# Second group norm ahead of the gates, z2 statistics inside the first norm, fewer statistics instructions per mixed slot

### Which function is being tuned?

```python
x = x + L0(group_norm(x))       # 4x4 windows, shifted; a 16x16 linear map in each window; shifted back
x = x + L1(group_norm(x), z2, z3)
def L1(z1, z2, z3, ...):        # channels last, 256 x 256 pixels, 64 channels
    a, b_, c = ln(z1), ln(z2), ln(z3)
    z12 = lin(a) * sigmoid(lin(a)); z13 = lin(a) * sigmoid(lin(a))
    p2  = lin(b_) * sigmoid(lin(b_)); p3 = lin(c) * sigmoid(lin(c))
    z = einsum('bikc,bkjc->bijc', p2, z12) + einsum('bikc,bjkc->bjic', p3, z13)
    return elu(sigmoid(lin(a)) * lin(ln(z)))
```

### What was edited?

- Chunk 4 of z2 gets its statistics in the gaps of the first group norm, so chunks 5, 6 and 7 take the places of 4, 5 and 6 between the mixing slots; the gates' stretch has no z2 statistics left.
- The last two z2 chunks are scaled by GpSimd and no longer by VectorE.
- Of a slot's 16 pixels a half-slot of 8 is now measured by two instructions of two pixels and one of four; the pixels measured together share one tuple pair, and their squares are split with a zero entry and a copied mean. The tuples come in another order, so the factors of Z12 and Z13 are read through other views.
- The second group norm's chain starts ahead of the first gate; the reciprocals are taken in three pieces and not four, ahead of the gates of units 19 to 21 instead of 21 to 24.
- The two buffers of turned x1 are swapped, so its first two units can be turned during the last gates.

```diff
--- before.py
+++ after.py
@@ -215,7 +215,7 @@
         lin = [mz.take(UNIT * TILE) for _ in range(2)]
         NPX = WB * ROWWIN
         mu, t_a, t_b = (Z[:, n * NPX:(n + 1) * NPX] for n in range(3))
-        zT = [Z[:, n * ROWWIN // 2 * TILE:(n + 1) * ROWWIN // 2 * TILE] for n in range(2)]
+        zT = [Z[:, n * ROWWIN // 2 * TILE:(n + 1) * ROWWIN // 2 * TILE] for n in (1, 0)]
 
         ua, ub = Arena(A), Arena(B)
         up_x = [S[0], S[2], ua.take(QPX), ua.take(QPX)]
@@ -278,7 +278,8 @@
 
         MIX_WB = [3, 2, 0, 1]
 
-        MIX_STATS = {CHUNKS_SET // 2: 13, CHUNKS_SET // 2 + 1: 22, CHUNKS_SET // 2 + 2: MIXSLOTS - 1}
+        GN_STATS = CHUNKS_SET // 2
+        MIX_STATS = {GN_STATS + 1: 13, GN_STATS + 2: 22, GN_STATS + 3: MIXSLOTS - 1}
 
         BY_DVE = [UNITS_SET + e for e in (6, 7)]
 
@@ -297,7 +298,7 @@
 
         def by_pool(unit):
 
-            return set_of(unit) in (P2, Z12) and unit not in BY_DVE and chunk_of(unit) not in (last_p2 - 1, last_p2)
+            return set_of(unit) in (P2, Z12) and unit not in BY_DVE
 
         def shifts(unit):
 
@@ -342,8 +343,8 @@
             if s == P3:
                 return view(of_3, (n * CHUNK_UNITS + u) * UNIT * 2, [[1, 2 * UNIT], [0, C]])
             if s == Z12:
-                return view(of_x, (n * CHUNK_UNITS + u) * UNIT * 2, [[1, 2 * UNIT], [0, C]])
-            return view(of_x, (n * CHUNK_UNITS + u) * 2, [[ROWWIN, WB // 2], [WB // 2 * ROWWIN, 2], [0, C]])
+                return view(of_x, (n * CHUNK_UNITS + u) * UNIT * 2, [[1, UNIT], [UNIT, 2], [0, C]])
+            return view(of_x, n * 2 * UNIT + u, [[ROWWIN, WB // 2], [WB // 2 * ROWWIN, 2], [0, C]])
 
         def p2_out(unit):
 
@@ -355,7 +356,7 @@
 
         def shaped(unit):
 
-            return unit_ap(unit, [[TILE, UNIT], [C, 2], [1, C]] if set_of(unit) == Z13 else [[C, 2 * UNIT], [1, C]])
+            return unit_ap(unit, [[TILE, UNIT], [C, 2], [1, C]] if set_of(unit) in (Z12, Z13) else [[C, 2 * UNIT], [1, C]])
 
 
         def group_ap(g):
@@ -629,18 +630,17 @@
                         turn(half + m - MIXSLOTS + 2)
 
                 for u in range(half, UNITS_SET):
-                    if u + 2 < UNITS_SET:
-                        turn(u + 2)
+                    turn(u + 2)
                     if u < half + 2:
 
                         pe.wait_ge(x1_r, MIXSLOTS - 1 + u - half)
                     project(u)
                     if u == half:
                         group_mean(gq[:, 0:WB], 3 * WB, 4)
-                    if u == half + 2:
+                    if u == half + 1:
                         group_mean(gq[:, 0:WB], 4 * WB, 5)
 
-                for e in range(8):
+                for e in range(2, 8):
                     turn(UNITS_SET + e)
                 for wb in range(WB // 2):
                     for e in range(8):
@@ -767,6 +767,7 @@
                         root(3)
                 act.wait_ge(gn_var, 1)
                 act.activation(gq[:, 2 * WB:3 * WB], gq[:, 2 * WB:3 * WB], ACT.Sqrt).then_inc(gn_root, 1)
+                root(GN_STATS)
 
                 act.wait_ge(bias_r, 1)
                 for m in range(MIXSLOTS):
@@ -797,14 +798,12 @@
                         copy_turned(half + m - MIXSLOTS + 2)
 
                 for u in range(half, UNITS_SET):
-                    sigmoid(u)
-                    if u == half + 3:
-                        root(last_p2)
+                    if u == half + 2:
                         act.wait_ge(gn_var, 2)
                         act.activation(t_a, t_b, ACT.Sqrt).then_inc(gn_root, 1)
-                    if u + 2 < UNITS_SET:
-                        copy_turned(u + 2)
-                for e in range(8):
+                    sigmoid(u)
+                    copy_turned(u + 2)
+                for e in range(2, 8):
                     copy_turned(UNITS_SET + e)
                 for wb in range(WB // 2):
                     for e in range(8):
@@ -869,9 +868,9 @@
                     at = (wb * 8 + k % PER_WB * 2 + piece % 2) * 6
                     dve.bn_stats(x_tuples[:, at:at + 6], xr[k][:, piece * BANK:(piece + 1) * BANK]).then_inc(x_bn, 1)
 
-                def pair_stats(t, px, src, at):
-
-                    return dve.bn_stats(t[:, 3 * px:3 * px + 6], view(src, at, [[1, C], [C, 2]]))
+                def pair_stats(t, px, src, at, step=C, n=2):
+
+                    return dve.bn_stats(t[:, 3 * px:3 * px + 6], view(src, at, [[1, C], [step, n]]))
 
                 def p_stats(n, quarters=range(4)):
 
@@ -995,14 +994,17 @@
                 ins.then_inc(gn_in, 1)
 
                 dve.wait_ge(gn_in, 1)
+                p_stats(GN_STATS, [0, 1])
                 dve.wait_ge(gn_mm, 1)
                 link(dve.tensor_copy(gm, bank[small_bank][:, 0:WB]))
                 link(dve.tensor_tensor(q, view(x_mv, 0, [[2, WB]]), gm, ALU.subtract))
                 link(dve.tensor_tensor(q, q, q, ALU.mult))
                 dve.tensor_tensor(q, q, view(x_mv, 1, [[2, WB]]), ALU.add).then_inc(gn_in, 1)
                 rs, sm = gq[:, 2 * WB:3 * WB], gq[:, WB:2 * WB]
+                p_stats(GN_STATS, [2])
                 dve.wait_ge(gn_mm, 2)
                 dve.tensor_scalar(rs, bank[small_bank][:, WB:2 * WB], EPS, None, ALU.add).then_inc(gn_var, 1)
+                p_stats(GN_STATS, [3])
                 dve.wait_ge(gn_root, 1)
                 link(dve.reciprocal(rs, rs))
                 dve.tensor_tensor(sm, rs, gm, ALU.mult).then_inc(gn_in, 1)
@@ -1016,13 +1018,20 @@
                 dve.tensor_scalar(bias_x, bank[small_bank][:, 2 * WB:3 * WB], -1.0, fcb, ALU.mult, ALU.add).then_inc(bias_r, 1)
 
 
+                others = view(m_tuples, 3 * (WB // 2 * ROWWIN + SLOT_H - 2), [[3 * SLOT_H, WB // 2 * ROWWIN // SLOT_H], [3, 2]])
+                dve.memset(view(others, 2, others.ap[1:]), 0.0)
                 for m in range(MIXSLOTS):
                     k, part = MIX_ORDER[m // 2], m % 2
                     dve.wait_ge(mixed, m + 1)
-                    for r in range(0, 2 * SLOT_H, 2):
-                        px = (k // PER_WB + r // SLOT_H * WB // 2) * ROWWIN + k % PER_WB * MIX_H + part * SLOT_H + r % SLOT_H
-                        ins = pair_stats(m_tuples, px, ps, (2 + 2 * (m % 3)) * BANK + r * C)
+                    for b in range(2):
+                        px = (k // PER_WB + b * WB // 2) * ROWWIN + k % PER_WB * MIX_H + part * SLOT_H
+                        at = (2 + 2 * (m % 3) + b) * BANK
+                        for n, r in enumerate((0, 4, 1, 5)[:2 if b else 4]):
+                            pair_stats(m_tuples, px + 2 * n, ps, at + r * C, 2 * C)
+                    ins = pair_stats(m_tuples, px + SLOT_H // 2, ps, at + C, 2 * C, SLOT_H // 2)
                     ins.then_inc(m_bn, 1)
+                    if m == 1:
+                        p_norm_of(GN_STATS)
                     for n, last in MIX_STATS.items():
                         if last - 4 < m <= last:
                             p_stats(n, [m - last + 3])
@@ -1034,16 +1043,15 @@
                 all_h = [[1, WB], [0, ROWWIN]]
                 s1 = gq[:, 5 * WB:6 * WB]
                 m_means, m_squares = view(m_tuples, 1, of_tuples), view(m_tuples, 2, of_tuples)
+                link(dve.tensor_copy(view(others, 1, others.ap[1:]), view(others, 1 - 3 * 2, others.ap[1:])))
                 link(dve.tensor_tensor(view(mu, 0, of_wb), m_means, view(bias_x, 0, all_h), ALU.add))
                 link(dve.tensor_reduce(s1, view(mu, 0, of_wb), AXIS.X, ALU.add))
                 dve.tensor_scalar(gq[:, 0:WB], s1, 1.0 / ROWWIN, None, ALU.mult).then_inc(gn_in, 1)
-                p_norm_of(last_p2 - 1)
+                p_norm_of(last_p2)
 
                 dve.wait_ge(st_A, 32 * len(X_A))
                 for u in range(half, UNITS_SET):
-                    if u < half + 4:
-                        p_stats(last_p2, [u - half])
-                    if u == half + 1:
+                    if u == half:
                         dve.wait_ge(gn_mm, 4)
                         link(dve.tensor_copy(gm, bank[small_bank][:, 3 * WB:4 * WB]))
                         link(dve.tensor_tensor(view(t_a, 0, of_wb), view(mu, 0, of_wb), view(gm, 0, all_h), ALU.subtract))
@@ -1052,25 +1060,22 @@
                                                       ALU.mult, ALU.add))
                         link(dve.tensor_reduce(s1, view(t_a, 0, of_wb), AXIS.X, ALU.add))
                         dve.tensor_scalar(gq[:, 0:WB], s1, 1.0 / ROWWIN, None, ALU.mult).then_inc(gn_in, 1)
-                    if u == half + 3:
+                    if u == half + 2:
 
                         dve.wait_ge(gn_mm, 5)
                         link(dve.tensor_scalar(s1, bank[small_bank][:, 4 * WB:5 * WB], EPS, EPS, ALU.add, ALU.mult))
                         dve.scalar_tensor_tensor(view(t_b, 0, of_wb), m_squares, 1.0 / C, view(s1, 0, all_h),
                                                  ALU.mult, ALU.add).then_inc(gn_var, 1)
-                    if u == half + 4:
```

(16 more changed lines are left out.)

### What did one profiled run look like?

One profiled execution on the slowest core, in us unless ns is written; L12 is line 12 of the kernel. 1 busy time (PEld: TensorE's weight loads), 2 busy tenths in 40 slices (PEclk: granted clock), 3 DMA queues, 4 the chain that ended last, 5 costly groups with the idle time before them and its releaser, 6 DMA issues.

```text
span 498.7 us, 9695 instructions; the slowest of 8 cores (484.8 to 498.7 us)
## 1 busy us (share of the span) xinstructions
PE 413.3 (83%) x3472; PEld 323.1 (65%) x3472; DVE 374.1 (75%) x981; ACT 276.1 (55%) x574; POOL 265.3 (53%) x238
## 2 busy tenths in 40 slices
PE   0786564998987878699889899999999998991993
PEld 0365454433333767587667899788888887991892
DVE  2987885788999878388777540489988984799595
ACT  1056462374766475477667633666666664234594
POOL 0699492000633338978988000376878740850397
PEclk9999786798999799799989899999999998997797
DMA  8969993199997444269995100344454405506935
GB/s 225 332 222 286 340 336 129 44 258 354 296 322 247 165 168 171 85 213 305 328 334 193 64 1 1 123 142 162 171 170 170 155 17 114 143 2 163 257 131 207
DMA packets 48599, 94.13 MB, mean 189 GB/s; under 512 B 18724, under 2 KB 35494, under 8 KB 40872
## 3 DMA queue, kind: packets, MB, share of 16 engines
q1 hardware_dynamic: 27304, 72.54, 44.6%
q10 hardware_dynamic: 21248, 20.97, 13.4%
HBM read 68.34 MB, written 25.17 MB: 187 GB/s over the span
## 4 chain that ended last, share of the span: by engine, by line
PE 47%; DVE 14%; POOL 13%; DMA 12%; ACT 7%; issue 4%; ACTq 1%; SPq 1%; POOLq 0%; DVEq 0%
PE ps L556 14%; PE ps L540 10%; PE ps L581 7%; DMA arena<-x 7%; PE ps L571 6%; DVE arena L874 6%; PE ps L626 5%; DMA arena<-z 4%; POOL arena L470 4%; POOL arena L467 4%; POOL arena L491 3%; POOL arena L519 2%; ACT arena L782 2%; DMA arena<-matrices 2%; ACT arena L779 2%
## 5 line engine op out<-in xcount | busy, mean ns | idle before, releaser
L467 POOL TENSOR_TENSOR arena<-arena 128x512 f32<-128x512 f32 x126 | 146.2, 1177 | 177.5 <-DVE arena L892 100.1
L556 PE MATMUL ps<-arena 64*128 64x128 f32 x1536 | 116.4, 294 | 1.7 <-ACT arena L711 1.1
L540 PE MATMUL ps<-arena 128*128 128x128 f32 x512 | 88.6, 301 | 26.2 <-ACT arena L711 15.7
L556 PEld LDWEIGHTS ps<-arena 64*128 64x128 f32 x1536 | 98.2, 196 | 18.7 <-issue 16.2
L719 ACT ACTIVATE arena<-ps 128x512 f32<-128x512 f32 x96 | 57.4, 598 | 70.2 <-PE ps L556 55.2
L937 DVE TENSOR_TENSOR arena<-ps,arena 128x512 f32<-128x512 f32 x80 | 55.0, 688 | 46.8 <-ACT arena L719 45.8
L540 PEld LDWEIGHTS ps<-arena 128*128 128x128 f32 x512 | 58.5, 149 | 47.3 <-issue 25.8
L711 ACT ACTIVATE arena<-ps 128x512 f32<-128x512 f32 x128 | 75.8, 595 | 9.2 <-PE ps L540 9.0
L626 PE MATMUL ps<-arena 128*128 128x512 f32 x128 | 62.8, 636 | 5.5 <-ACT arena L782 5.5
L922 DVE TENSOR_TENSOR arena<-arena 128x512 f32<-128x512 f32 x74 | 65.2, 891 | 0.1
L874 DVE BATCH_NORM_STATS2 arena<-arena 128x6 f32<-128x128 f32 x256 | 54.0, 280 | 11.9 <-DMA arena<-z 11.9
(11 more groups left out here) (113 smaller groups left out, 398.6 us busy)
## 6 DMA issues: line engine op xcount, KB each, us to landing
arena<-z SPq DMA_DIRECT2D x24, 1024.0 KB, 6.9
arena<-x SPq DMA_DIRECT2D x16, 1024.0 KB, 20.7
x_cols<-arena ACTq DMA_DIRECT2D x16, 512.0 KB, 4.6
x_rows<-arena ACTq DMA_DIRECT2D x16, 512.0 KB, 6.4
arena<-x_cols SPq DMA_DIRECT2D x8, 1024.0 KB, 7.6
arena<-x_rows SPq DMA_DIRECT2D x8, 1024.0 KB, 5.2
sg_d<-arena ACTq DMA_DIRECT2D x16, 256.0 KB, 7.3
arena<-x_cols SPq DMA_DIRECT2D x16, 256.0 KB, 6.3
```

The costliest lines, as they stand in the source:

```text
L467: pool.tensor_tensor(x, x, factor_ap(unit, shift_p, shift_3, shift_x), ALU.add).then_inc(shifted, 1)
L540: ins = pe.transpose(bank[unit % 2][:, t * P:(t + 1) * P], x[:, t * TILE:(t + 1) * TILE], ident)
L556: ins = pe.matmul(o, x, w, start=True, stop=True)
```

### What were the times without the change?

| what | value |
|---|---|
| time, median of 3 runs | 501.46 us (500.09 to 501.79) |
| profiled execution: time, span | 500.51 us, 498.7 us |
| VectorE busy, share of the span | 374.1 us, 75% |
| TensorE busy | 413.3 us, 83% |
| first group norm's chain | 80.4 to 87.5 us |
| mixing, 88 to 163 us | VectorE busy 66.25 of 75 us, TensorE 66.15 us |
| 163 to 188 us (first gates of the second half) | VectorE 19.59, GpSimd 8.43 of 25 us |
| 188 to 206 us (last gates) | VectorE 13.85, GpSimd 17.23 of 18 us |
| 206 to 280 us (Z12) | TensorE 66.94, VectorE 53.01, GpSimd 59.63 of 74 us |

### Did it help?

New time over old: 0.986, so faster.

The changed kernel took 493.1 us (median of 4 runs, 491.98 to 494.34); the kernel before took 501.62 us in the same comparison. The ratio is 0.986, with a 95% interval from 0.9821 to 0.9899: 5 to 9 us faster. The forecast was 496.5 us. The ratios, and the means over several runs given further on, are of fast runs alone (a program on all 8 cores has a slower state too), so they are not quite the quotients of the medians.

What follows compares the result with a forecast made beforehand. The prediction took VectorE to set the pace almost alone, with GpSimd scaling x1 for TensorE only after VectorE's second-norm chain. 6.5 us gained, less 0.6 and less 1, gave 5 us: 496.5 us, range 492.5 to 500.3 us.

Steps and rivals of the forecast that it cites:

- The x1 norm 8 us sooner, GpSimd done near 196 us: Second norm's chain, ending at 188.15 us before: expected 8 us earlier, so GpSimd's scaling finishes near 196, not 204.17 us.
- Z12 starts 6.5 us sooner, as the gates and VectorE's own two scalings become the limit: Start of the phase after the gates: 6.5 us earlier rather than 8, limited by last gates and two VectorE-scaled units.
- 0.6 us added to the first norm's chain, by z2 statistics in its gaps: First norm's gaps: two quarters fit the first, but the one ahead of the reciprocal meets 0.28 us; about 0.6 us added.
- A stall of about 4 us for the load of z2's chunk 5, mixing 1 us longer on balance: Mixing, eleventh slot: chunk 5 wanted near 112.7 us, load issued at 108.9 takes 8 to 10 us; mixing ends 1 us later.
- a saving of 1 us from the slots: Mixing slots: of about 2 us saved by one statistics instruction less per slot, half was expected to be visible.
- 2 us of loss from the stall: Mixing: of the stall of about 4 us for chunk 5, 2 us was expected to replace a stall already there.
- 0.08 us in each of 32 slots: Mixing slots: one statistics instruction of 0.21 us less against a longer one, estimated to save about 2 us in all.
- The later phases pass the gain on nearly whole: Phases after the start of Z12, paced by TensorE and loads issued relative to its turns: keep the 5 us nearly whole.

### Why was the prediction right, and what it missed?

The measured cause: before, GpSimd's scaling of the first x1 units ended last ahead of Z12, the phase of the projections of x1 by columns. TensorE waited 1.92 us for it, and on six of eight cores its clock was then at the lower level as Z12 began. The change lets the x1 norm be ready 7.35 us sooner, so that GpSimd is ahead of the gates and TensorE waits for it on no core. With GpSimd alone held back until 26 z2 units were gated, the changed kernel ran at 0.9985 of the kernel before, in place of 0.986: Z12 started 4.3 us later and took 2.05 us longer. That one delay returns nearly all. The granted clock of whole executions agrees. On the chip of that run its mean over all cores was 0.939 in 14 runs of the kernel before, 0.931 in 8 with GpSimd held back, and 0.946 in 8 of the kernel before with only its reciprocals taken in three pieces and not four: 30.2, 34.1 and 26.5 us of full-speed time lost.

- **The x1 norm 8 us sooner, GpSimd done near 196 us.** Right: 7.35 us sooner (26.95 to 19.6 us after the mix), and GpSimd's sixth unit ended at 194.83 us on the slowest core.
- **Z12 starts 6.5 us sooner, as the gates and VectorE's own two scalings become the limit.** 5.3 us, counted from the end of mixing (46.6 to 41.3 us). That GpSimd would no longer be the limit was right: with the second norm's chain put back between the gates the norm came 3.9 us later and Z12 only 0.5 us later. The new limit was half right. It is the gates' turns and projections on TensorE, and then the turning of six x1 units, which waits for ScalarE's copies: 5.40 us from the last gate's projection to Z12 on all eight cores. VectorE's last two scalings are close behind but do not set it. The second ends at 200.79 us, 0.77 us before its unit is turned (timelines of VectorE and TensorE after, core 3):

```profile
196.43 1.43 DVE L921 TENSOR_TENSOR arena<-arena 128x512 f32<-128x512 f32 x1
197.78 0.68 DVE L936 TENSOR_TENSOR arena<-ps,arena 128x512 f32<-128x512 f32 x1
198.38 0.94 DVE L918 TENSOR_TENSOR arena<-arena 128x512 f32<-128x512 f32 x1
199.36 1.43 DVE L921 TENSOR_TENSOR arena<-arena 128x512 f32<-128x512 f32 x1
200.71 0.68 DVE L936 TENSOR_TENSOR arena<-ps,arena 128x512 f32<-128x512 f32 x1
```

```profile
200.16 1.12 PE L541 MATMUL ps<-arena 128*128 128x128 f32 x8 [0.29 <-ACT arena L711]
201.56 0.63 PE L541 MATMUL ps<-arena 128*128 128x128 f32 x4 [0.29 <-ACT arena L711]
202.88 0.92 PE L572 MATMUL ps<-arena 64*128 64x192 f32 x8 [0.69 <-ACT arena L711]
```

- **0.6 us added to the first norm's chain, by z2 statistics in its gaps.** Measured 0.35 us (7.45 to 7.8 us).
- **A stall of about 4 us for the load of z2's chunk 5, mixing 1 us longer on balance.** The stall came, 4.37 us on the slowest core, but mixing kept its length (73.1 and 73.05 us). With the z2 statistics alone put back in their old places, and so without the stall, mixing took 71.65 us: the stall costs 1.4 us net, and what is left of the change in a slot (seven statistics instructions in place of eight) gives about the same back. With the norm's chain and the scalings put back as well the difference was 0.75 us (72.9 and 72.15 us), so these are sizes to within half a us. The forecast took a saving of 1 us from the slots and 2 us of loss from the stall. Its 0.08 us in each of 32 slots makes 2.6 us, where it wrote about 2; VectorE's statistics from PSUM fell from 53.3 to 51.3 us busy.
- **The later phases pass the gain on nearly whole.** This step failed. They passed it on and the first of them added 2.25 us: Z12 went from 69.55 to 67.3 us, as TensorE's granted clock no longer fell at its start (six of eight cores before, none after), where the fall had taken 2.2 to 2.5 us of full-speed time from it. Averaged over all eight cores that fall is 1.8 us. Later falls of the clock in Z12 took 1.9 us on average before and 0.6 us after, and whether the change has a part in those is not shown. The chain of waits showed the wait for GpSimd ahead of Z12, and the same trace holds the granted clock around it, 0.81 and then 0.51 in the 5 us on either side of Z12's start on core 6, but the forecast priced the wait alone.

Summed by stages, 5.3 less 0.35 plus 2.25 is 7.2 us, inside the 5 to 9 us of the measured interval; the forecast's 6.5 less 0.6 less 1 was 5. Its 1.2 us too much at Z12's start and the 1.25 us of losses that did not come cancel, which was luck; what is left of the difference is Z12's 2.25 us.

The named parts of the change do not add up, as they share a threshold. With the norm's chain alone put back between the gates the ratio to the kernel before was 0.9869, with eight scalings alone put back on VectorE 0.9872, with both 0.9909. In the first two TensorE waited for GpSimd on no core, in the third 1.61 us on all eight. And one small part was worth much: the kernel before with its reciprocals in three pieces in place of four, and nothing else, ran at 0.9908. Z12 started 1.05 us sooner, the clock stayed up at its start on all cores, and it was 2.45 us shorter.

The Trainium skill's page "TensorE: Matmul & The Clock Gate", section "HAM oscillation — how this bites in real kernels", describes a kernel whose TensorE waits for data, is throttled in the wait, and starts its next tile cold. The traces here agree in kind, with an engine in the place of the DMA: after waits for GpSimd, 16 matmuls took 2.68 us, and 1.56 us once the clock was back. They do not agree on every core, as two with the same waits kept the clock.

What stays open: the clock at Z12's start is read from one profiled execution a kernel. With the chain put back between the gates, the scalings back on VectorE and the z2 statistics back in their places, Z12 started 45.6 us after the mix, as with GpSimd held back, yet only two cores lost clock, both ahead of Z12, and the phase lasted 66.2 us. TensorE's wait for GpSimd was 1.61 us there, as with the chain and scalings alone put back, where six cores lost clock. So the wait for GpSimd alone does not decide whether the clock falls; what does, on a given core, was not settled. Nor was the statistics change in a slot run alone; its worth is read from the mixing stage of a kernel that had other parts with it.

### What carries over to other kernels?

A wait of TensorE on the last producer ahead of a dense phase is to be priced with the granted clock of the stretch behind it: here a change that let the phase start 1.05 us sooner was worth 4.6 us (2.6 to 6.6). When undoing each part of a change alone costs nothing, undo pairs, or delay the one engine that the theory names: a single added wait told more than four partial undos. Before adding up what is taken off an engine, find the next limit behind it, since all beyond that is idle time.

### What did the runs show of the hardware?

TensorE's clock fell without any single long wait: on core 6 before, the waits in the last 5 us ahead of Z12 were 1.92 us and a few below 1 us, with TensorE busy 2.18 of 5 us, and the clock was 0.51 in the next 5 us. Nor do the waits decide it: cores 0 and 2 of the same execution had them alike, 1.91 us the longest, and stayed at 1.00.

GpSimd's 128x512 operation took 1.04 to 1.06 us alone and 1.37 to 1.56 us while VectorE ran operations with both inputs in SBUF (its scalings). VectorE pays too: its scaling of a z2 unit took 0.62 us with GpSimd idle and 0.93 us while GpSimd ran. The kernel before, core 6, VectorE and then GpSimd, whose 1.04 us has only a gate of VectorE beside it:

```profile
185.52 0.62 DVE L922 TENSOR_TENSOR arena<-arena 128x512 f32<-128x512 f32 x1
...
189.39 0.93 DVE L922 TENSOR_TENSOR arena<-arena 128x512 f32<-128x512 f32 x1
```

```profile
189.85 1.37 POOL L470 TENSOR_TENSOR arena<-arena 128x512 f32<-128x512 f32 x1
...
195.20 1.04 POOL L470 TENSOR_TENSOR arena<-arena 128x512 f32<-128x512 f32 x1
```

The Trainium skill's page "SBUF — State Buffer", section "Who interferes with whom", says that a VectorE instruction with two SBUF inputs contends with a GpSimd instruction that reads SBUF; these rows agree. With the eight scalings put back on VectorE, GpSimd took 16.0 us for its first six x1 units, against 12.95 us in the changed kernel.

A stall can hide another: in the changed kernel a store's issue on ScalarE's queue was held 3.61 us at 113.19 us (2.55 us at the same place before, 0.45 us for most), inside VectorE's wait for chunk 5:

```profile
112.83 0.33 ACTq L789 DMA_DIRECT2D x_cols<-arena  x1
113.19 3.61 ACTq L791 DMA_DIRECT2D x_rows<-arena  x1
```
